# Attention products in four column tiles instead of two, with the denominators summed apart

## The diff under test

The attention products are split by query halves too: four tiles of 32 columns, each with 256 queries, into four strips of 32 rows of `att` and its first 256 columns. The column of ones leaves `values`. GpSimd adds the exponentials of two key blocks (`pairs`), and TensorE multiplies both sums by a 128x32 matrix of ones, again in four tiles, into the other 256 columns of `att`. The denominators go from `raw` straight to `dens`, and are no longer gathered from DRAM. `square` shares the buffer of `inv_den`. `UNITS` and the times of the other jobs are arranged anew, and a unit now comes three score steps behind, not two.

```diff
-COLS = 2 * D + 1
+COLS = 2 * D
...
-UNITS = (2, 1, 2, 1, 2, 1, 1, 2, 1, 0, 1, 1, 1, 2, 1, 3, 0, 3, 1, 2, 2, 2)
+UNITS = (1, 2, 1, 2, 1, 1, 2, 1, 2, 2, 1, 1, 1, 1, 3, 1, 2, 2, 2, 2, 1, 0)
...
-_order = [(-1, STEPS - 2), (-1, STEPS - 1)] + [(0, _u) for _u in range(STEPS - 2)]
+_order = [(-1, _u) for _u in range(STEPS - 3, STEPS)] + [(0, _u) for _u in range(STEPS - 3)]
...
+        pairs, ones = sb("pairs", [P, 2, 2, T], fp32), sb("ones", [P, COLS], fp32)
...
-        inv_den, square = sb("inv_den", [P, CH, T], fp32), sb("square", [P, CH, T], fp32)
+        inv_den = sb("inv_den", [P, CH, T], fp32)
+
+        square = inv_den
...
                 for a in range(2):
-                    sp.dma_start(moments_dram[p][HALF * a + j], raw[j % 2][STRIP * a:STRIP * a + COLS, :])\
-                        .then_inc(moments_out[j % 2].sem, 16)
...
+                    sp.dma_start(moments_dram[p][HALF * a + j].rearrange("c (q t) -> q c t", q=2),
+                                 raw[j % 2][STRIP * a:STRIP * a + STRIP, 0:T // 2]).then_inc(moments_out[j % 2].sem, 16)
+                for a in range(2):
+                    row = HALF * (HALF * a + j)
+                    sp.dma_start(dens[row:row + HALF, :], raw[j % 2][STRIP * a:STRIP * a + STRIP:COLS, T // 2:T])\
+                        .then_inc(den_in[j % 2].sem, 16)
...
                 for a in range(2):
-                    last = nc.tensor.matmul(att[STRIP * a:STRIP * a + COLS, :], values[p][:, kb, HALF * a + h, :],
-                                            probs[h % 2][:, kb, a, :], start=(kb == 0), stop=(kb == KB - 1))
+                    for half in range(2):
+                        row = COLS * (2 * a + half)
+                        last = nc.tensor.matmul(att[row:row + COLS, 0:T // 2], values[p][:, kb, HALF * a + h, :],
+                                                probs[h % 2][:, kb, a, half * T // 2:half * T // 2 + T // 2],
+                                                start=(kb == 0), stop=(kb == KB - 1))
                 last.then_inc(att_done.sem, 1)
+                if kb == KB - 1:
+                    total(d, h)
+
+            def total(d, h):
+
+                pe.wait_ge(*pair_made.after(d, 2 * h + 2))
+                for j in range(2):
+                    for a in range(2):
+                        for half in range(2):
+                            row = COLS * (2 * a + half)
+                            last = nc.tensor.matmul(att[row:row + COLS, T // 2:T], ones[:, :],
+                                                    pairs[:, j, a, half * T // 2:half * T // 2 + T // 2],
+                                                    start=(j == 0), stop=(j == 1))
+                last.then_inc(total_made.sem, 1)
...
-                act.wait_ge(*att_done.after(d, KB * j + KB))
-
+                act.wait_ge(*total_made.after(d, j + 1))
...
+            def add_pair(d, n):
+
+                h, j = divmod(n, 2)
+                pool.wait_ge(*exp_done.after(d, 2 * n + 2))
+                if j == 0:
+                    pool.wait_ge(*total_made.after(d, h))
+                nc.gpsimd.tensor_tensor(out=pairs[:, j, :, :], in0=probs[h % 2][:, 2 * j, :, :],
+                                        in1=probs[h % 2][:, 2 * j + 1, :, :], op=ALU.add).then_inc(pair_made.sem, 1)
```

More of the change, by code:

```diff
@@ L29 @@
 BLOCKS = 22
-UNITS = (2, 1, 2, 1, 2, 1, 1, 2, 1, 0, 1, 1, 1, 2, 1, 3, 0, 3, 1, 2, 2, 2)
+UNITS = (1, 2, 1, 2, 1, 1, 2, 1, 2, 2, 1, 1, 1, 1, 3, 1, 2, 2, 2, 2, 1, 0)
 assert len(UNITS) == BLOCKS and sum(UNITS) == STEPS
-LEAD = 22
+LEAD = 23
 AT = {
[3 rows of a table removed]
[L40 to L44, removed]
[3 rows of a table added]
+    "load k": -50, "load v": -10, "load x": 21, "load mask": 14, "load ctx 1": 17, "mask": 22, "x sums 0": 25,
+    "x sums 1": 26, "mean^2": 33, "sqrt x": 36, "sqrt": 36, "scale 0": 46, "result": 54, "v^2": -3, "mask x 0": 21,
+    "mask x 1": 24, "invert": 25, "stats": 26, "mean": 31, "ex2": 32, "var": 35, "x scale": 36, "x shift": 38,
+    "x mask": 39, "scale 1": 46, "load shift 0": -4, "load shift 1": 8, "gather mean": 25, "gather ex2": 27,
+    "store inv": 25, "load inv": 29,
@@ L45 @@
 }
 AT_LAST = {
[3 rows of a table removed]
-    "invert": 26, "stats": 27, "mean": 28, "ex2": 33, "var": 34, "x scale": 37, "x shift": 37, "x mask": 39,
-    "scale 1": 49, "gather dens": 23, "gather mean": 28, "gather ex2": 24, "store inv": 25, "load inv": 29,
-    "sqrt x": 33,
-}
-STACK_LOADS = {0: {-36: 1, -30: 2, -28: 1, -27: 2, -26: 1, -24: 1, -23: 2, -22: 2},
-               1: {-24: 1, -22: 2, -21: 1, -20: 2, -18: 1, -14: 1, -12: 2, -11: 1, -10: 1}}
[3 rows of a table added]
+    "invert": 28, "stats": 25, "mean": 31, "ex2": 31, "var": 35, "x scale": 40, "x shift": 41, "x mask": 42,
@@ L58 @@
+    "scale 1": 46, "gather mean": 23, "gather ex2": 27, "store inv": 26, "load inv": 28, "sqrt x": 35,
+}
+STACK_LOADS = {0: {-36: 2, -30: 1, -29: 1, -28: 2, -26: 1, -25: 1, -23: 1, -22: 1, -21: 1, -20: 1},
+               1: {-24: 2, -23: 2, -21: 1, -18: 1, -16: 1, -14: 1, -11: 2, -10: 1, -9: 1}}
 assert all(sum(_by.values()) == 4 * len(Q_PARTS) for _by in STACK_LOADS.values())
-assert all(_t[_e] >= _t["gather dens"] for _t in (AT, AT_LAST) for _e in ("gather mean", "gather ex2"))
 assert all(_t[f"{_e} 0"] <= _t[f"{_e} 1"] for _t in (AT, AT_LAST) for _e in ("mask x", "x sums"))
+assert all(_t["mean"] <= _t["ex2"] for _t in (AT, AT_LAST))
@@ L241, in build @@
         ONES = [3, 5]
-        CONSTS = [4, 8]
-        VALUES_READY = 6
+        CONSTS = [4, 7]
+        VALUES_READY = 5
         wq_in, wk_in, mask_u8_in = sem("wq_in"), sem("wk_in"), sem("mask_u8_in")
@@ L255, in build @@
         moments_out = [Tally(f"moments_out{n}", 16 * HALF) for n in range(2)]
-        mean_in, ex2_in, den_in = Tally("mean_in", 16 * 2), Tally("ex2_in", 16 * 2), Tally("den_in", 16)
+        mean_in, ex2_in, den_in = Tally("mean_in", 16 * 2), Tally("ex2_in", 16 * 2), [Tally(f"den_in{n}", 16 * HALF) for n in range(2)]
         inv_out, inv_in = Tally("inv_out", 16), Tally("inv_in", 16 * CH)
@@ L270, in build @@
         part1 = [Tally(f"part1_{n}", 2) for n in "qk"]
+        pair_made, total_made = Tally("pair_made", 2 * HALF), Tally("total_made", HALF)
         neg1, neg2 = Tally("neg1", 2), Tally("neg2", 2)
@@ L383, in store_moments @@
                     sp.sem_inc(turns, 1)
-                    sp.wait_ge(*den_in.after(d - 1, 0))
+                    sp.wait_ge(*inv_out.after(d, 0))
                 for a in range(2):
-                    sp.dma_start(moments_dram[p][HALF * a + j], raw[j % 2][STRIP * a:STRIP * a + COLS, :])\
-                        .then_inc(moments_out[j % 2].sem, 16)
[L389 to L397, removed]
+                    sp.dma_start(moments_dram[p][HALF * a + j].rearrange("c (q t) -> q c t", q=2),
[4 more added lines that the diff above has]
+                        .then_inc(den_in[j % 2].sem, 16)
             def gather(d, p, dst, n, into):
                 sp.wait_ge(*x_shifted.after(d, 0))
+                for done in moments_out:
+                    sp.sem_inc(turns, 1)
+                    sp.wait_ge(*done.after(d + 1, 0))
                 for a in range(2):
@@ L420, in spread_inverses @@
                 sp.wait_ge(*ex2_made.after(d, 0))
+                sp.sem_inc(turns, 1)
+                sp.wait_ge(*x_sumsq.after(d, 2))
                 for half in range(CH):
@@ L441, in body @@
                             store_moments(b - later, (p + later) % 2, j)
-                    d = due(b, m, "gather dens")
-                    if d is not None:
-                        gather_dens(d, d % 2)
                     d = due(b, m, "gather mean")
@@ L638, in exp @@
                     act.wait_ge(*att_done.after(b, t - KB))
+                    act.sem_inc(turns, 1)
+                    act.wait_ge(*pair_made.after(b, 2 * h - 2))
                 act.wait_ge(*made["st"].after(b, t + 1))
@@ L712, in copy_moments @@
             def copy_moments(d, j):
-                act.wait_ge(*att_done.after(d, KB * j + KB))
+                act.wait_ge(*total_made.after(d, j + 1))
                 act.wait_ge(*moments_out[j % 2].after(d, 32 * (j // 2)))
+                act.wait_ge(*den_in[j % 2].after(d, 32 * (j // 2)))
                 nc.scalar.activation(raw[j % 2][:, :], att[:, :], ACT.Copy).then_inc(att_copied.sem, 1)
@@ L763, in body @@
                         act.wait_ge(*mask_in_.after(d, 16))
+                        if d > 0:
+                            act.wait_ge(*x1_made.after(d - 1, 2))
                         nc.scalar.activation(mask_b[:, :], mask_b8[:, :], ACT.Copy, accum_out=stats[:, 0:1])\
@@ L769, in body @@
                             act.wait_ge(*x_masked.after(d, half + 1))
+                            if half == 0:
+                                act.wait_ge(*var_made.after(d, 0))
                             nc.scalar.activation(xs[:, half, :], xs[:, half, :], ACT.Copy,
@@ L777, in body @@
```

(15 more changed lines are left out.)

## The program it belongs to

```python
attn = jax.nn.softmax(jnp.einsum('bhqd,bhdk->bhqk', q * scale, k), axis=-1)
mean = jnp.einsum('bhqk,bhkd->bhqd', attn, v)
ex2 = jnp.einsum('bhqk,bhkd->bhqd', attn, v * v)
std = jnp.sqrt(jax.nn.relu(ex2 - mean * mean))
out = (xn * std + mean) * mask          # xn: x, normalised along its positions
# second layer: q from out, k and v from the context, softmax, v * attn + out
```

## Where the time went without the edit

| | |
|---|---|
| median of three runs | 1382.66 us |
| the profiled execution | 1381.47 us |
| its span | 1379.2 us |
| TensorE busy (granted clock 0.978) | 1322.3 us, 96% |
| VectorE busy | 914.1 us, 66% |
| ScalarE busy | 916.8 us, 66% |
| GpSimd busy | 167.1 us, 12% |
| chain of waits: TensorE's share | 85%, of it the attention products 31% |

### One profiled run, no edit

One profiled execution on the slowest core, in us unless ns is written; L12 is line 12 of the kernel. 1 busy time (PEld: TensorE's weight loads), 2 busy tenths in 40 slices (PEclk: granted clock), 3 DMA queues, 4 the chain that ended last, 5 costly groups with the idle time before them and its releaser, 6 DMA issues.

```text
span 1379.2 us, 16792 instructions
## 1 busy us (share of the span) xinstructions
PE 1322.3 (96%) x5600; PEld 510.8 (37%) x5600; DVE 914.1 (66%) x1062; ACT 916.8 (66%) x1298; POOL 167.1 (12%) x124
## 2 busy tenths in 40 slices
PE   4899999999999999999999999999999999999985
PEld 1333333434343343434334333333434334343332
DVE  5765766767667676776667677666766767686333
ACT  1366677677766777676776766667676766767653
POOL 5202011110201111020110102011010111100000
PEclk7799999999999999999999999999999999999997
DMA  8635544444534454364455444445454444531220
GB/s 153 130 75 127 119 116 100 129 106 107 126 109 120 97 135 99 106 133 108 103 118 130 91 121 120 115 105 121 116 99 128 111 104 110 103 102 46 84 90 15
DMA packets 95269, 149.21 MB, mean 108 GB/s; under 512 B 19888, under 2 KB 25024, under 8 KB 95184
## 3 DMA queue, kind: packets, MB, share of 16 engines
q1 hardware_dynamic: 66752, 96.76, 31.6%
q10 hardware_dynamic: 28432, 51.39, 13.9%
HBM read 70.46 MB, written 26.25 MB: 70 GB/s over the span
## 4 chain that ended last, share of the span: by engine, by line
PE 85%; DVE 5%; ACT 4%; issue 3%; DMA 2%; SPq 1%; ACTq 0%; DVEq 0%
PE att L599 31%; PE spare L483 12%; PE ring L571 10%; PE ring L586 10%; PE spare L504 9%; PE spare L510 8%; DVE row_max L939 3%; ACT probs L640 2%; PE ring L520 2%; PE spare L543 1%; DVE stats L1021 1%; PE ring L483 1%; PE ring L510 1%; DMA b1v_sb<-b1v_dram 1%; ACT probs L688 0%
## 5 line engine op out<-in xcount | busy, mean ns | idle before, releaser
L939 DVE TENSOR_REDUCE row_max<-ring 128x2 f32<-128x1024 f32 x512 | 610.5, 1221 | 268.7 <-PE ring L586 223.1
L640 ACT ACTIVATE probs<-ring 128x1024 f32<-128x1024 f32 x512 | 506.3, 1023 | 144.5 <-PE ring L571 142.8
L599 PE MATMUL att<-probs,values 128*33 128x512 f32 x2048 | 505.3, 604 | 0.5
L586 PE MATMUL ring<-k_stack,q_stack 49*128 49x512 f32 x1024 | 230.7, 449 | 13.2 <-DVE row_max L939 7.5
L571 PE MATMUL ring<-q_stack,k_stack 51*128 51x512 f32 x1024 | 226.2, 440 | 8.2 <-DVE row_max L939 4.1
L599 PEld LDWEIGHTS att<-probs,values 128*33 128x33 f32 x2048 | 93.0, 110 | 232.4 <-issue 229.3
L586 PEld LDWEIGHTS ring<-k_stack,q_stack 49*128 49x128 f32 x1024 | 97.8, 188 | 127.1 <-issue 66.7
L571 PEld LDWEIGHTS ring<-q_stack,k_stack 51*128 51x128 f32 x1024 | 96.3, 186 | 130.4 <-issue 71.9
L837 POOL TENSOR_TENSOR split_k<-split_k 128x512 fp32r<-128x512 f32 x32 | 40.7, 1272 | 638.7 <-ACT split_k L728 638.7
L510 PE MATMUL spare<-probs2T,values 128*128 128x512 f32 x224 | 111.1, 618 | 0.2 <-issue 0.2
L726 ACT ACTIVATE split_q<-spare,bq_sb 128x512 fp32r<-128x512 f32 x30 | 20.7, 689 | 104.3 <-PE spare L483 104.3
(11 more groups left out here) (97 smaller groups left out, 1004.0 us busy)
## 6 DMA issues: line engine op xcount, KB each, us to landing
k_stack<-split_k SPq DMA_DIRECT2D x192, 128.0 KB, 4.8
q_stack<-split_q SPq DMA_DIRECT2D x192, 128.0 KB, 4.4
moments_dram<-raw SPq DMA_DIRECT2D x256, 66.0 KB
xs<-x_dram ACTq DMA_DIRECT2D x32, 512.0 KB, 4.3
ctx_v<-ctx_dram ACTq DMA_DIRECT2D x32, 512.0 KB, 4.2
ctx_k<-ctx_dram ACTq DMA_DIRECT2D x16, 512.0 KB, 8.1
mean<-moments_dram SPq DMA_DIRECT2D x32, 256.0 KB
ex<-moments_dram SPq DMA_DIRECT2D x32, 256.0 KB
```

What stands on the lines that cost most here:

```text
L586: last = nc.tensor.matmul(ps[:, a, :], q_stack[o][rows, h, qb * P:qb * P + P], k_stack[o][rows, h, :], start=True, stop=True)
L599: last = nc.tensor.matmul(att[STRIP * a:STRIP * a + COLS, :], values[p][:, kb, HALF * a + h, :], probs[h % 2][:, kb, a, :], start=(kb == 0 ...
L640: nc.scalar.activation(probs[h % 2][:, kb, :, :], slot("st", b, t), ACT.Exp, scale=SCALE).then_inc(exp_done.sem, 1)
L939: nc.vector.reduce_max(row_max[:, t // 16, :, t % 16], slot("mx", d, t), axis=AX.X).then_inc(max_done.sem, 2)
```

## Measured

The edit cost 11.5% of the run time.

The changed kernel takes 1543.47 us (median of four runs, 1538.53 to 1545.49) against 1382.39 us before: 1.1148 times as long, 95% interval 1.1128 to 1.1168. The forecast was 1300 us.

What follows compares the result with a forecast made beforehand. TensorE was taken to bound the kernel, busy 1322.3 of 1379.2 us. 1382.7 - 110 (net work leaving TensorE) + 27 (waits in short blocks) = 1300 us, range 1262 to 1372.

Steps and rivals of the forecast that it cites:

- The time of a unit: Attention products on TensorE: four tiles side by side, 0.43 us a unit; 220 us leave, 110 us return for the sums.
- The strongest way to the other side: TensorE's doubled, halved instructions limited by issue or weight load: about 1600 us in full, 1400 at 0.075 us; slower 0.16.
- GpSimd's additions, "650 us, off the path": GpSimd's sums of exponentials: 256 x 2.5 = 650 us, off the path; two take 5 us per 10.8 us head pair.
- "25 to 30 us" for short blocks: Blocks without a filler become shorter than two maxima plus latency; TensorE waits there for ring slots, 25 to 30 us.

## Afterwards

### Why the prediction was wrong

The prediction said 1300 us, the kernel took 1543.5. **The main cause is that GpSimd's 256 additions of 1024 elements hold up VectorE.** With the additions cut to 8 elements the changed kernel took 1385.9 us, 158 us less. A product of VectorE on SBUF that needs 0.68 us took 1.60 us in the mean beside them, and an operation on two elements per partition took 2.06 us instead of 0.16. The maxima behind them come late, and TensorE's waits for them are 97.8 us in the changed kernel against 11.0 with the small additions.

- *The time of a unit, right.* The step was that four tiles run side by side and a group of 256 columns costs 0.43 us, so that 220 us leave TensorE and 110 come back with the matrix of ones. With the additions cut to 8 elements the chain of waits shows one unit (two heads by one block of 128 keys) in 0.57 us and two in 1.00, so 0.43 us for a further unit, and 0.86 us for the two groups with the matrix of ones of a head pair. The Trainium skill, TensorEngine Tiling (Array Packing), section Key Properties, says that different tiles can load weights and multiply in parallel; by that rule, the traces agree, with eight pairs of load and product in 0.43 us.
- *The strongest way to the other side, wrong in its mechanism.* It was an instruction rate of 0.075 to 0.11 us per pair of load and product. It is 0.43 / 8 = 0.054 us. The kernel did become slower, but by another way, which had no term and no chance of its own in the forecast.
- *GpSimd's additions, "650 us, off the path", put at nothing: this step failed.* Their size was about right (626.4 us), and TensorE stood still for their sums for only 5.0 us. The step asked who waits for the sums, and not what the additions hold while they run. With the same additions put beside the kernel before, into a buffer that nobody reads, the time rose from 1382 to 1418.3 us; the same put behind the small additions of the changed kernel took it from 1385.9 to 1512.8 us. With each addition of the changed kernel split into two of half the length it took 1446.2 us instead of 1543.5, while GpSimd was busy 65 us longer. This is a wait for a whole instruction and no sharing: the products of 512 elements that begin during a GpSimd instruction end 545 to 552 ns after it, whenever they began. The Trainium skill, SBUF — State Buffer, section Who interferes with whom, says that a VectorE instruction with two SBUF inputs contends with a GpSimd instruction that reads SBUF, and that one with at most one SBUF input outside the modes that use both ports does not. By that rule, the rows agree: maxima from PSUM stay at 1.22 us beside the additions, and so does the sum of a PSUM and an SBUF tensor at 0.75; the differences and products of two SBUF tensors rise from 1.22 to 2.93 and from 0.68 to 1.60 us. The clamp, which reads one SBUF tensor, was held as well (0.69 to 2.47 us); no run here shows in which mode it ran.
- *The trace of the kernel before had the sign.* There GpSimd subtracts for 1.27 us at a time (`split_k`), and one line of VectorE with three SBUF inputs takes 1020 ns in the mean, where two others of the same kind and size take 745. The line, and one of its places in the timeline:

```profile
L983 DVE SCALAR_TENSOR_TENSOR x<-xs,stats,ex 128x512 f32<-128x512 f32 x32 | 31.4, 1020 | 1.8 <-ACT ex L787 1.8
```

```profile
745.84 1.27 POOL L837 TENSOR_TENSOR split_k<-split_k 128x512 fp32r<-128x512 f32 x1 [31.89 <-ACT split_k L728]
...
746.27 2.05 DVE L983 SCALAR_TENSOR_TENSOR x<-xs,stats,ex 128x512 f32<-128x512 f32 x2
```

  Of its 32 operations 13 begin during such a subtraction; they take 1378 to 1696 ns and end 545 to 548 ns after it. The other 19 take 732 to 752 ns. The forecast did not look at what VectorE does while GpSimd is busy.
- *"25 to 30 us" for short blocks in which TensorE waits for ring slots: too small, and the order of jobs was left out.* Two numbers measure it. With the four tiles and the products with ones put into the old order, without additions, the kernel took 1319.2 us: 63 of the 110 us arrive and 47 do not, with TensorE idle for 27 of 1000 us at a clock of 1.00 and the chain of waits at 13% ScalarE and 10% VectorE instead of 4% and 5%. The changed kernel with small additions took 1385.9 us for the same TensorE work, another 67 us for the new order with its new stores and its shared buffer. The forecast put all of that at nothing. TensorE was busy 60 us longer there for the same products, since its clock was granted at 0.93 to 0.97 in the middle of the kernel and not at 1.00. In its stretch of the second layer's softmax TensorE was busy for 22.5 of 25.3 us at a mean granted clock of 0.86, where the old order with the same tiles kept 1.00. What in the order does this was not found: putting the old list of units per block back alone took 1448.4 us, as TensorE then waited 65.8 us for the copy of the bank in which the products are summed.

In sum, from medians: 1382.4 - 63.2 (tiles, old order) + 66.7 (new order) + 157.6 (additions) = 1543.5 us. It comes out by construction, as each term is the difference of two neighbouring runs, and the three depend on one another: the additions cost 36 us beside the kernel before and 158 us in the changed one.

### What to carry to other kernels

An engine with spare time is not free of cost: before moving work to GpSimd, list VectorE's instructions with SBUF inputs, look in the trace of the kernel before for one of them that takes two different times, and count each as delayed by the rest of the GpSimd instruction that it meets; if the work must stay there, cut it into short instructions. Of 110 us of work taken from the bounding engine 63 arrived, so sum it block by block against the second engine's time. And try a new product and a new order of jobs apart: here the one gained 63 us and the other lost 67.

### What the runs showed of the hardware

- Four tiles of 32 columns took pairs of load and product 0.054 us apart (0.43 / 8), with no loss against the two tiles of 33 columns: a unit in four streams of 256 columns took 0.43 us, in two streams of 512 it took 0.86.
- A VectorE operation of two elements per partition took 2057 ns in the mean beside GpSimd's additions, and 161 ns without them. The wait is recorded as busy time: VectorE's busy time rose by 218 us without any work added.
- GpSimd is held as well: its additions take 2368 ns at the median and up to 3349 ns. The 14 that began during a VectorE difference of 1024 elements took 3333 ns in the mean.
- With small additions TensorE's clock fell to 1.2 GHz for a part of each batch, in the stretch in which it waited (a mean of 0.86 in 25.3 us with 2.7 us of idle time). In one batch it was granted at 1.00 while TensorE was busy for 5.01 of 5.75 us, and at 0.57 in the 7.10 us behind. About 34 us of additional products in this stretch (an estimate) lifted the kernel's mean from 0.935 to 0.958, at a time within 0.2% of the other (1385.9 and 1387.4 us).
